# Attention of a macaron block: output products in groups of two pairs inside the units, and softmax normalized on the values' products

**Profiler page.** How to read it: one execution, slowest core, us unless ns; L and a number is a source line. 1 busy time by engine, 2 the same in 40 slices (tenths; PEclk the granted TensorE clock), 3 DMA queues, 4 the chain that set the end, 5 groups by cost and what they waited for, 6 DMA issues and landing times.

```text
span 974.8 us, 13410 instructions
## 1 busy us (share of the span) xinstructions
PE 903.6 (93%) x4881; PEld 719.9 (74%) x4881; DVE 529.6 (54%) x1434; ACT 462.0 (47%) x1178; POOL 245.4 (25%) x297
## 2 busy tenths in 40 slices
PE   5989999999878999999999999999998999999997
PEld 4878888887746666767777767677666788888885
DVE  4742234225877777467775577855777352223222
ACT  4510010002778889278884598853888210010000
POOL 3030004000544444134442244431542040000000
PEclk9989999999989999999999999999999999999999
DMA  8995000001221100030000111001000690001001
GB/s 259 330 425 185 0 1 1 1 1 53 98 67 44 44 20 1 1 101 31 26 19 1 68 44 45 20 1 68 1 1 1 245 426 41 1 1 44 1 0 44
DMA packets 24403, 67.23 MB, mean 69 GB/s; under 512 B 6049, under 2 KB 12193, under 8 KB 21521
## 3 DMA queue, kind: packets, MB, share of 16 engines
q1 hardware_dynamic: 20896, 66.00, 18.4%
q10 hardware_dynamic: 3440, 0.36, 0.3%
HBM read 46.96 MB, written 19.40 MB: 68 GB/s over the span
## 4 chain that ended last, share of the span: by engine, by line
PE 69%; ACT 19%; DVE 8%; issue 3%; DMA 1%; POOL 0%; ACTq 0%; DVEq 0%
PE bank L577 25%; PE bank L589 12%; PE bank L779 9%; ACT PR L977 7%; ACT SB L964 7%; PE bank L761 5%; PE bank L728 5%; PE bank L746 4%; ACT PT L985 4%; DVE PR L1282 3%; DVE PR L1270 2%; PE bank L691 1%; PE bank L680 1%; PE bank L643 1%; PE bank L547 1%
## 5 line engine op out<-in xcount | busy, mean ns | idle before, releaser
L577 PE MATMUL bank<-XT,W 128*128 128x512 f32 (+1 forms) x1056 | 249.2, 393 | 2.6 <-DVE XT L1068 2.6
L577 PEld LDWEIGHTS bank<-XT,W 128*128 128x128 f32 (+1 forms) x1056 | 197.7, 187 | 47.5 <-DVE XT L1068 2.9
L882 ACT ACTIVATE S<-bank 128x512 f32<-128x512 f32 (+1 forms) x44 | 26.3, 598 | 311.3 <-PE bank L577 311.3
L1133 DVE TENSOR_TENSOR H<-bank,S 128x512 f32<-128x512 f32 (+1 forms) x44 | 30.4, 691 | 249.8 <-PE bank L577 249.8
L977 ACT ACTIVATE PR<-PR,small 128x512 f32<-128x512 f32 (+3 forms) x256 | 140.7, 553 | 13.0 <-DVE small L1270 13.0
L746 PE MATMUL bank<-ident,PR 128*128 128x128 f32 x640 | 106.2, 281 | 35.8 <-DVE PR L1282 19.5
L728 PE MATMUL bank<-KT,QH 128*128 128x512 f32 (+3 forms) x512 | 134.6, 344 | 2.4 <-DVE small L1270 2.4
L474 POOL TENSOR_TENSOR QF<-QF,SB 64x512 f32<-64x512 f32 x64 | 81.6, 1276 | 177.4 <-DVE SB L1259 174.9
L1270 DVE CUSTOM_DVE_ANT_0 PR<-bank,mask 128x512 f32<-128x512 f32 (+3 forms) x256 | 111.4, 486 | 7.1 <-PE bank L728 6.3
L746 PEld LDWEIGHTS bank<-ident,PR 128*128 128x128 f32 x640 | 71.6, 141 | 58.5 <-DVE PR L1282 30.2
L1282 DVE TENSOR_SCALAR PR<-PR,small 128x128 f32<-128x128 f32 (+3 forms) x256 | 111.2, 495 | 2.3
(11 more groups left out here) (119 smaller groups left out, 1116.1 us busy)
## 6 DMA issues: line engine op xcount, KB each, us to landing
w_scratch<-W SPq DMA_DIRECT2D x11, 1536.0 KB, 18.4
W<-w_scratch SPq DMA_DIRECT2D x11, 1536.0 KB, 24.0
PV<-in_pair_v SPq DMA_DIRECT2D x16, 576.0 KB, 4.8
PQ<-in_pair_q SPq DMA_DIRECT2D x16, 448.0 KB, 3.4
raw_gu<-in_gate_w SPq DMA_DIRECT2D x10, 256.0 KB, 4.4
raw_gu<-in_up_w SPq DMA_DIRECT2D x10, 256.0 KB, 4.9
raw_d<-in_down_w SPq DMA_DIRECT2D x10, 256.0 KB, 6.0
xres<-in_x SPq DMA_DIRECT2D x1, 2048.0 KB, 10.6
```

What stands on the lines that cost most here:

```text
L577: mm = pe.matmul(b[0:p, :], W[:, slot(j), 2 * i + w, k * P:k * P + p], XT[:, x, k, :], start=(k == 0 and w == 0 and x == 0), stop=(k == KD ...
```

**Starting point.**

| | before |
|---|---|
| median of 3 runs (lowest to highest) | 977.21 us (977.12 to 978.99) |
| the profiled execution: its time, its span | 976.56 us, 974.8 us |
| TensorE matmul busy | 903.6 us (93%) |
| VectorE busy | 529.6 us (54%) |
| ScalarE busy | 462.0 us (47%) |
| GpSimd busy | 245.4 us (25%) |
| granted TensorE clock, mean | 0.989 |
| chain that ended last | PE 69%, ACT 19%, DVE 8% |
| normalization L1282, VectorE | 111.2 us, 256 instructions |
| exponentials L977, ScalarE | 140.7 us, 256 instructions |
| copies of transposed probabilities L985, ScalarE | 95.5 us, 192 instructions |
| output products L779, TensorE | 88.4 us, 384 matmuls |

**Reference program.**

```python
x = x + 0.5 * ffn(layernorm(x), ...)      # gate, up, down, each with a rank-16 addition
x = x + attention(layernorm(x), ...)
x = x + 0.5 * ffn(layernorm(x), ...)

# attention, per head
q = rmsnorm(h @ Wq_a, q_a_ln_w) @ Wq_b            # 128 plain + 64 rotary columns
compressed, k_pe = split(h @ Wkv_a)               # 64 + 64
kv = rmsnorm(compressed, kv_a_ln_w) @ Wkv_b       # 128 keys + 128 values
scores = where(causal, qf @ kf.T * scale, min)
probs = softmax(scores)
o = probs @ v
return concat_heads(o) @ Wo
```

**Modification.** Groups are of two pairs, and there is one continuous run of 64 units. Output tile `u - 10` is made in unit `u`, between the second scores and the second transposes; `OT` and `WVO` are double. Probabilities are transposed unnormalized. The reciprocals of a pair's sums are copied 64 wide, transposed on TensorE into a bank (`turn_sums`), copied by ScalarE (`RT`), and multiplied onto the values' products by VectorE (`OTF`), which also rounds the high part; GpSimd subtracts for the low part. Of the three copies of transposed probabilities, the middle one is VectorE's. The reload of the feed-forward weights, except the first, waits for the last low part.

```diff
-PAIRS = 4
+PAIRS = 2
-UNITS = 4 * PAIRS
+UNITS = 4 * N_PAIRS
+OUT_AT = 10
...
-RING_USES = {"turn": (), "absorb": ("ab",), "wvo": ("wvo",), "queries": ("q0", "q1"), "values": ()}
+RING_USES = {"turn": (), "absorb": ("ab",), "wvo": ("wvo",), "queries": ("q0", "q1"), "values": ("norm",)}
...
+def out_of(u):
+    return (u - OUT_AT) if OUT_AT <= u else None
...
@@ GpSimd
+                def values_lo(pb):
+                    pool.wait_ge(s_othi, pb + 1)
...
+                    nc.gpsimd.tensor_tensor(tiles[:, :, 1, p % PAIRS, :], OTF[:, pb % 2].rearrange("p (t n) -> p t n", t=QT4),
+                                            tiles[:, :, 0, p % PAIRS, :].bitcast(F32), ALU.subtract).then_inc(s_otlo, 1)
@@ TensorE
-                def turn_probs(g, u, n):
+                def turn_probs(u, n):
+                    m = 3 * u + n
                     if n == 0:
-                        pe.wait_ge(s_norm, nth(g) * UNITS + u + 1)
-                    m = 3 * u + n
-                    if not (g is None or (u == 0 and n < 2)):
-                        pe.wait_ge(s_pt, nth(g) * 3 * UNITS + m - 1)
+                        pe.wait_ge(s_exp, 4 * (u + 1))
+                        if u > 0:
+                            pe.wait_ge(s_ptD, u)
+                    elif n == 1:
+                        if u > 0:
+                            pe.wait_ge(s_pt, 2 * u)
+                    else:
+                        pe.wait_ge(s_pt, 2 * u + 1)
...
+                def turn_sums(pb):
+                    pe.wait_ge(s_rb, pb + 1)
+                    q_bank_free(pe, "norm", pb)
+                    o = q_bank("norm", pb)
+                    for q in range(QT4):
+                        mm = pe.matmul(o[:, q * P:(q + 1) * P], RB[:, q].rearrange("p h c -> p (h c)"), ident[:],
+                                       start=(q == 0), stop=True, is_transpose=True, skip_group_check=True)
+                    mm.then_inc(s_rt, 1)
...
+                def values(pb):
                     b = pb % 2
                     if pb >= 1:
-                        pe.wait_ge(s_otlo, nth(g) * 2 * PAIRS + pb)
+                        pe.wait_ge(s_otf, pb)
+                    turn_sums(pb)
...
+                for u in STEPS:
+                    for n in range(3):
+                        if u < UNITS:
+                            scores(u, n)
+                        if n == 1 and out_of(u) is not None:
+                            out_product(out_of(u))
+                        turn_probs(u - 2, n)
+                    for work, i in fills(u):
+                        if work in work_of:
+                            work_of[work](i)
+                values(N_PB - 1)
+                for n in range(out_of(STEPS[-1]) + 1, GROUPS * TT):
+                    if n == GROUPS * TT - 1:
+                        for i in range(CT):
+                            turn_x(2, 0, i)
+                    out_product(n)
@@ ScalarE
+                def sums_turned(pb):
+                    act.wait_ge(s_rt, pb + 1)
+                    if pb >= 1:
+                        act.wait_ge(s_otf, pb)
+                    nc.scalar.copy(RT[:], q_bank("norm", pb)[:]).then_inc(s_rtc, 1)
...
+                for u in STEPS:
+                    probs_turned(u - 2, 0)
+                    if u < UNITS:
+                        exponentials(u, 0)
+                        exponentials(u, 1)
+                    probs_turned(u - 2, 2)
+                    if u < UNITS:
+                        exponentials(u, 2)
...
@@ VectorE
-                def normalize(g, u):
...
+                def reciprocals(pb):
+                    dve.wait_ge(s_exp, 8 * (pb + 1))
+                    nc.vector.reciprocal(recip[:, pb % 4], sums[:, pb % 4]).then_inc(s_rcp, 1)
+                    dve.wait_ge(s_rcp, pb + 1)
+                    if pb >= 1:
+                        dve.wait_ge(s_rt, pb)
+                    nc.vector.tensor_copy(RB[:], recip[:, pb % 4].unsqueeze(-1).broadcast_to([P, QT4, 2, CR])).then_inc(s_rb, 1)
+
+                def probs_turned(u):
+                    m = 3 * u + 1
+                    dve.wait_ge(s_tr, m + 1)
+                    nc.vector.tensor_copy(PT[:, u % 3, 512:1024], bank[3 + m % 2][:]).then_inc(s_ptD, 1)
+                def values_hi(pb):
...
+                    nc.vector.tensor_tensor(OTF[:, pb % 2], bank[5][:], RT[:],
+                                            ALU.mult).then_inc(s_otf, 1)
+                    dve.wait_ge(s_otf, pb + 1)
+                    nc.vector.tensor_copy(OT[:, p // PAIRS % 2, QT4 * b:QT4 * (b + 1), 0, p % PAIRS, :],
+                                          OTF[:, pb % 2].rearrange("p (t n) -> p t n", t=QT4)).then_inc(s_othi, 1)
...
+                for u in STEPS:
+                    if u < UNITS:
+                        row_max(u, 0)
+                        row_max(u, 1)
+                    if out_of(u) is not None:
+                        add_out(out_of(u))
+                    probs_turned(u - 2)
+                    if u < UNITS:
+                        row_max(u, 2)
+                    if u % 2 == 1:
+                        reciprocals((u - 3) // 2)
+                    for work, i in fills(u):
+                        if work in work_of:
+                            work_of[work](i)
...
@@ SyncE
-            sp.wait_ge(s_pv, 2 * PAIRS * GROUPS)
-            for j in range(HT):
+            load_w(0)
+            sp.wait_ge(s_otlo, N_PB)
+            for j in range(1, HT):
+                load_w(j)
```

More of the change, by code:

```diff
@@ L53, with fills @@
 B_BLOCKS = {"gate": (0, HT, 0), "up": (HT, HT, 3), "down": (2 * HT, KD, 6)}
-def fills(u, last):
+def fills(u):
     work = []
-    if u % 4 == 2 and not (last and u >= 10):
+    if u % 4 == 2 and u // 4 + 2 < N_PAIRS:
         work.append(("turn", u // 4 + 2))
-    if u % 4 == 0 and not (last and u >= 12):
+    if u % 4 == 0 and u // 4 + 1 < N_PAIRS:
         work.append(("absorb", u // 4 + 1))
-    if u % 4 == 0 and u // 4 + 1 < PAIRS:
-        work.append(("wvo", u // 4 + 1))
+    if u % 4 == 0:
+        work.append(("wvo", u // 4 - 1))
     if u % 2 == 0 and 4 <= u:
         work.append(("values", (u - 4) // 2))
-    if u % 2 == 1 and not (last and u >= 13):
+    if u % 2 == 1 and (u + 3) // 2 < N_PB:
         work.append(("queries", (u + 3) // 2))
@@ L73, with ring_uses @@
 STEPS = range(FIRST, FIRST + UNITS)
-RING_USES = {"turn": (), "absorb": ("ab",), "wvo": ("wvo",), "queries": ("q0", "q1"), "values": ()}
[L77 to L86, removed]
+OUT_AT = 10
+RING_USES = {"turn": (), "absorb": ("ab",), "wvo": ("wvo",), "queries": ("q0", "q1"), "values": ("norm",)}
+def out_of(u):
+    return (u - OUT_AT) if OUT_AT <= u else None
+def ring_uses():
+    before = [("absorb", 0), ("absorb", 1), ("queries", 0), ("queries", 1), ("queries", 2)]
+    uses = [(n, i) for work, i in before for n in RING_USES[work]]
+    for u in STEPS:
+        if out_of(u) is not None:
+            uses.append(("out", out_of(u)))
+        uses += [(n, i) for work, i in fills(u) for n in RING_USES[work]]
+    uses.append(("norm", N_PB - 1))
+    uses += [("out", n) for n in range(out_of(STEPS[-1]) + 1, GROUPS * TT)]
+    return uses
 def slot(j):
@@ L247, in prog @@
         s_mx = sem("s_mx")
-        s_nb = sem("s_nb")
         s_exp = sem("s_exp")
         s_rcp = sem("s_rcp")
-        s_norm = sem("s_norm")
+        s_rb = sem("s_rb")
+        s_rt = sem("s_rt")
+        s_rtc = sem("s_rtc")
+        s_otf = sem("s_otf")
         s_tr = sem("s_tr")
@@ L270, in prep_bank, with q_bank, q_bank_free @@
             return bank[3 * ((HT - j) % 2) + i]
[L272 to L287, removed]
+        ring = ring_uses()
+        frees = {"ab": (s_ablo, 1, 1), "wvo": (s_wvolo, 1, 1), "q0": (s_rope, 3, 1), "q1": (s_rope, 3, 2),
+                 "norm": (s_rtc, 1, 1), "out": (s_xadd, 1, 1)}
+        def q_bank(*use):
+            return bank[6 + ring.index(use) % 2]
+        def q_bank_free(pe, *use):
+            n = ring.index(use) - 2
             if n < 0:
                 return
[L290 to L301, removed]
+            name, i = ring[n]
+            done, per_use, count = frees[name]
+            pe.wait_ge(done, per_use * i + count)
         block = ctx.enter_context(nc.Block())
@@ L354, in _, with load_w @@
             load_out(1, 1)
[L355 to L363, removed]
-            sp.wait_ge(s_pv, 2 * PAIRS * GROUPS)
-            for j in range(HT):
+            for k in range(1, N_PAIRS + 1):
+                if k + 1 < N_PAIRS:
+                    sp.wait_ge(s_ab, k)
+                    sp.wait_ge(s_pewts, k)
+                    load_pair(k + 1, (k + 1) % 2)
+                if 2 <= k < N_PAIRS:
+                    sp.wait_ge(s_wvo, k - 1)
+                    load_out(k, k % 2)
+            def load_w(j):
                 sp.dma_start(W[:, slot(j)].rearrange("p a n -> p (a n)").bitcast(F32), w_scratch[j]).then_inc(s_wl[j], 16)
+            load_w(0)
+            sp.wait_ge(s_otlo, N_PB)
```

(223 more changed lines are left out.)

164 lines of the change are left out of this document (84 added, 80 removed).

**Effect.** The edit cost 3.7% of the run time.

The changed kernel takes 1013.67 us (median of 4 runs, 1012.55 to 1015.72) against 977.17 us: ratio 1.0371, 95% interval 1.035 to 1.0392, slower.

The account below looks back on a forecast made before the run. TensorE was taken to bound the attention stage: -34 us of stalls and +14 us of new transposes give -20; giving back 4 us for the first units, 3 at the end and 3 for waits leaves -10, 967 us, range 957 to 975.

Parts of the forecast that it names:

- waits left over in the new kernel: In the attention stage, 3 us given back from the expected gain for waits of TensorE that remain.
- the new transposes: Four transposes added per pair and batch on TensorE: 0.44 us for four, 14 us in 32 rounds.
- Its case for slower: Late rotary step or addition on VectorE stops TensorE ahead of output tiles: 0.5 us per unit, 999 us; slower 0.08.
- the stalls between matmuls: In the attention units, stalls with pipeline refills cost TensorE 2.1 us per four units, 34 us over 64, all won.
- The end of the stage: 3 us given back: a tile takes 1.4 us instead of 2.8, hiding less layer norm and input splitting.
- Four units with four tiles: Four units without stalls take 23.1 us on TensorE; each output tile adds 1.4 us, four new transposes 0.44.
- the 111 us taken off VectorE: The normalization, L1282, 111 us of VectorE, leaves the way to the transposes, so TensorE has work while others catch up.

**Why the prediction was wrong.**

The forecast was 967 us, 10 us faster; measured were 1013.7 us, 36.5 us slower.

**The main cause.** The transposes of the softmax sums' reciprocals (the turned sums) take one of the two banks that pass in turn among output tiles, query weights, output weights and queries. In every fourth unit they come right behind the query and the output weights, so they wait until the query weights' bank, filled just ahead of them, has been read. ScalarE reaches it after an exponential and two roundings, VectorE after ScalarE, and TensorE stands still for 2.0 us or more, 14 times, 31.5 us. In 12 of the 14 cases its granted clock then falls, to a mean of 0.50 to 0.69 over 4 us, and the values' product takes 3.4 to 4.4 us instead of 2.4. With the same work and only the order changed, so that the reciprocals come ahead of the weights, the kernel took 963.6 us, 48 us less than the changed kernel and 1.2% faster than before. With the wait left in and matmuls put into the gap it took 992.7 us with the clock at full rate over the values: of the 48 us, about 29 are the wait and 19 the clock. The changed kernel's own trace has the same price: four units take 33.8 us where the clock falls behind the wait and 32.2 us in the two cases where it doesn't.

**What failed.** The forecast allowed 3 us for waits left over in the new kernel. That term failed: one kind of wait, with the clock behind it, cost 48 us. The prediction costed the new transposes by their time on TensorE alone and not by the bank that they take, that is, by the earlier use whose release they wait for. Its case for slower named these two banks, but had TensorE wait ahead of output tiles for a rotary step or an addition; the changed kernel's waits are ahead of the reciprocals' transposes, for the query weights. It put that case at 0.5 us per unit and 999 us; the wait was of that size, 2 us per four units, and the part above 999 us is the clock, which no term held. The trace of the kernel before shows both outcomes: behind a standstill of 1.00 us ahead of the transposes (up to 550.80) the clock stayed at 1.00, and behind one of 2.13 us (up to 297.40, with two of about 1 us ahead of it) it was 0.57 over the next 4 us.

```profile
297.40 0.77 PE L746 MATMUL bank<-ident,PR 128*128 128x128 f32 x4 [2.13 <-DVE PR L1282]
...
550.80 0.66 PE L746 MATMUL bank<-ident,PR 128*128 128x128 f32 x4 [1.00 <-DVE PR L1282]
```

```profile
297.40:301.40 4.00, 4.00 (x20) 4.00 (x21) 1.52 (x7) 1.31 (x3) 3.92 (x9) 0.57 0.00 0
550.80:554.80 4.00, 3.82 (x25) 3.40 (x26) 2.98 (x10) 3.95 (x13) 2.46 (x2) 1.00 0.00 1
```

**What held.** The normalization no longer kept TensorE waiting: the idle time ahead of the probabilities' transposes fell from 35.8 to 3.6 us. Most of that needs no new normalization, though: with the tiles in the units and the normalization as before it is 9.0 us. The forecast had the stalls between matmuls at 34 us and let the change win them all; with the reciprocals first TensorE has no gap from 366 to 740 us, and 4.5 us of waits from 300 to 366 us. The turned sums were put at 0.44 us each, 14 us; without them, with the normalization as before, the kernel took 947.9 us, 1.66% or 16 us less than with them ahead of the weights. The end of the stage was put at 3 us: with the reciprocals first, the last eight tiles and the input's turning take 15.9 us (757.44 to 773.32), where half of 22 us and 1.6 us make 12.6. Four units with four tiles were in sum 23.1 + 4 x 1.4 + 2 x 0.44 = 29.6 us and measured 30.15. So 967 us is close to what this change gives in another order, 963.6 us; that is no merit of the number, since the order was in the diff.

**Which half pays.** The output tiles inside the units pay. Made in one go for each group of two pairs, with all else as in the kernel with the reciprocals first, they cost 45 us (1008.2 us): TensorE then waits near 1.9 us twice in eight units, and the clock falls behind 8 of these 14 waits. The Trainium skill ("Perfetto Trace Analysis", Optimization Strategy) says that where the most contended engine changes over time, interleaving the regimes may improve the time. These runs agree in part, with 45 us: TensorE is the busiest in both, but in the kernel before it is 100% busy in the output products, with ScalarE nearly idle, and 92% in the units, with ScalarE 91%. Normalizing on the values' products isn't a gain here: VectorE could hide the old normalization (86% busy, TensorE 100%), whereas the new one needs TensorE, which has no idle time there to give. The prediction counted the 111 us taken off VectorE as part of what frees the 34 us; the run without that part was faster. Two things went with the tiles in that run and weren't tried apart: the one continuous run of units in place of four groups, and VectorE's share of the copies. So the 2.9%, 28 us, by which it is faster than the kernel before are those of all three.

**Not settled.** Why two of the changed kernel's fourteen waits, and six of the fourteen in the kernel with the tiles in batches, left the clock alone wasn't tried. The changed kernel's first matmul of the first feed-forward starts 3.1 us later than before's in the two profiled executions (55.89 against 52.74 us); in the profiled executions of the four kernels of the experiments it starts between 51.7 and 53.0 us, so it was left out of the account.

**What to carry to other kernels.**

Where buffers pass in a ring, write out the order of uses with the new one in it, and read for each use which engine releases the one before it in that buffer and when that engine gets there by its own queue; a cheap instruction in the wrong place costs the wait of its predecessor. Moving work off an engine that isn't the bottleneck can cost more than it gives if it adds to the one that is: here it cost 16 us. Try first to fill the bottleneck's waits with its own later work. Where TensorE stands still for about 2 us again and again, add a term for the clock behind it: here 29 us of waits brought 19 us more.

**What the runs showed of the hardware.**

- Waits of TensorE of 1.84, 1.95 and 2.0 us were followed by a granted clock of 0.55 to 0.63 over the next 3.6 to 4.1 us, but not each time: the clock fell behind 12 of the changed kernel's 14 waits of 2.0 to 3.6 us, and behind 8 of 14 waits of 1.83 to 1.95 us with the tiles in batches. It stayed at 1.00 behind waits of 1.0 us in the kernel before. With eight matmuls in place of the standstill of 2 us it stayed at 1.00 over the values.
- A fp32 transpose of 128 x 128 in a run of four takes 0.13 us from start to start with the change of instruction kind included (561.29 to 561.82 for four), although the duration of each in the profile is 0.27 us.
